# Graph layer with experts: the second edge list is ranked beside the first buckets of the in-direction, and its tiles are sorted in a burst per bucket

### What does this kernel compute?

```python
def conv(x, W, b, src, dst):
    msgs = (x @ W.T + b)[src]
    return segment_sum(msgs, dst) / maximum(count(dst), 1)

h = layernorm(x)                        # 6250 nodes x 256
inputs = concat(conv(h, W_in, b_in, src, dst), conv(h, W_out, b_out, dst, src))
gi, gh = inputs @ W_ih.T + b_ih, h @ W_hh.T + b_hh      # 100000 edges
r, z = sigmoid(gi_r + gh_r), sigmoid(gi_i + gh_i)
n = tanh(gi_n + r * gh_n)
x = x + (1 - z) * h + z * n
f = layernorm(x)
w, i = top_k(softmax(relu(f @ r_w1 + r_b1) @ r_w2 + r_b2), 2)
x = x + sum over the two chosen experts of softmax(w) * (three-layer expert)(f)
```

### Which lines change?

- The second list is no longer ranked ahead of the first sort. Its counts, bases and places are made in chunks during buckets 0 to 7 of direction 0, on VectorE and TensorE, in front of and between that bucket's visits.
- Its 784 tiles are sorted in buckets 8 to 48: ahead of each bucket's visits stands one burst of 5 groups of 4 tiles (`BURST = (5, 0)`), instead of 3 tiles in each visit. ScalarE makes two of each group's four slot rows and VectorE the other two.
- Of the first list 512 tiles are sorted instead of 480, and 272 are scattered instead of 304.
- The layernorm rows (`ln_rows` on ScalarE, `low_rows` on VectorE) are written between the turns of the first sort; a turn is 16 tiles.
- A bucket's place is worked out with two pairs of PSUM banks in turn, not four, since the visits need the others. The weight folding of TensorE is cut into two parts that stand in the middle and at the end of the first ranking.
- Direction 0 has 49 buckets instead of 50, and the expert weights are loaded from ScalarE's queue after the second ranking.

```diff
-SORTED_TILES = 480
+SORTED_TILES = 512
...
+FIRST_TURNS = 2
+ROW_TURNS = 3
+COUNT_CHUNKS = ((0, 4), (4, 7), (7, 10), (10, 13))
+PLACE_CHUNKS = (0, 5, 10, 14, 19, 23, 28, 32, 37, 41, 46, 50)
+SORT_BUCKET = 8
+BURST = (5, 0)
+TURN = 4
...
-            act.wait_ge(S["rows_scaled"], 1)
-            for s_ in range(LN_GROUPS):
-                ln_rows(s_)
...
+            first_columns(0, FIRST_TURNS)
+            act.wait_ge(S["rows_scaled"], 1)
+            for s_ in range(LN_GROUPS):
+                ln_rows(s_)
+                first_columns(FIRST_TURNS + s_ * ROW_TURNS, FIRST_TURNS + (s_ + 1) * ROW_TURNS)
...
+            def later_columns(r, first, last):
+                for g in range(first, last):
+                    act.wait_ge(S["sort_used"], r * (sum(BURST) * TURN) + (SORT_GROUPS + g + 1))
+                    act.sem_inc(S["turn"], 1)
+                    for i in ACT_TILES:
+                        slot_steps(1, r * (sum(BURST) * TURN * GROUP) + (g * GROUP + i),
+                                   slot_step[:, g % SETS * GROUP + i, :])
+
+            def bucket_columns(r, n_, limit=None):
+                first = n_ * sum(BURST)
+                ends = [min(e_, limit or e_) for e_ in (first, first + BURST[0], first + sum(BURST))]
+                later_columns(r, ends[0], ends[1])
+                spill_mean(r * TURN + (SORT_BUCKET + n_ - 1), (n_ + 1) % 2)
+                later_columns(r, ends[1], ends[2])
...
-                def merge(k, pair, m):
-                    e.copy_predicated(two(position), two(slot_step[:, onehot_at + k, 0:NS].bitcast(U16)),
-                                      pairs[pair][:, :, 0:HS]).then_inc(S["merged"], 1)
-                    v.wait_ge(S["merged"], m)
-
-                for b in range(4):
-                    onehot(slice(b, b + 1), b)
-                for h_ in range(PLACE_GROUPS):
-                    for b in (2 * h_ + 4, 2 * h_ + 5):
-                        if b < NB:
-                            onehot(slice(b, b + 1), b % 8)
-                    v.wait_ge(S["onehot_used"], u0 + COUNT_GROUPS + 3 + h_)
-                    for b in (2 * h_, 2 * h_ + 1):
-                        merge(b % 8, b % 4, d * NB + b + 5)
-                    if d == 1 and h_ in PLACE_LOW:
-                        low_rows(len(COUNT_LOW) + PLACE_LOW.index(h_))
+                for b in range(GROUP):
+                    onehot(b, b, iota_bucket)
+
+            def place_keys(d, first, last):
+                for b in range(first, last):
+                    if b + GROUP < NB:
+                        onehot(b + GROUP, (b + GROUP) % 8, iota_bucket)
+                    v.wait_ge(S["place_summed"], d * NB + b + 1)
+                    e.copy_predicated(two(position), two(slot_step[:, onehot_at + b % 8, 0:NS].bitcast(U16)),
+                                      pairs[b % 2][:, :, 0:HS]).then_inc(S["merged"], 1)
+                    v.wait_ge(S["merged"], d * NB + b + 3)
...
-            positions(0)
-            row_scales()
-            positions(1)
+                v.sem_inc(S["ranked"], 1)
+
+            payloads(0)
+            count_keys(0, 0, COUNT_GROUPS)
+            slot_counts(0)
+            slot_bases(0)
+            place_keys(0, 0, NB)
+            slots_and_rows(0)
...
-            def visit_tiles(d, at_, past, more=None):
-
-                if d == 0:
-                    v.wait_ge(S["node_onehot_used"], at_ + (OH + 1 - SETS))
+            def later_groups(r, first, last):
+                for g in range(first, last):
+                    v.wait_ge(S["sort_used"], r * (sum(BURST) * TURN) + (SORT_GROUPS + g + 1))
                     v.sem_inc(S["turn"], 1)
-                    if more is not None:
-                        visit_sort(at_ * VISIT_TILES + more, VISIT_TILES, at_)
-                    for i in range(VISIT_TILES):
-                        visit_sort(at_ * VISIT_TILES + past + i, i, at_)
-
-            def decode(d):
+                    for i in range(GROUP):
+                        buf = g % SETS * GROUP + i
+                        sort_step(1, r * (sum(BURST) * TURN * GROUP) + (g * GROUP + i), i, row_word[:, buf, :],
+                                  slot_step[:, buf, :])
...
+            first_groups(0, FIRST_TURNS)
+            row_scales()
+            for s_ in range(LN_GROUPS):
+                first_groups(FIRST_TURNS + s_ * ROW_TURNS, FIRST_TURNS + (s_ + 1) * ROW_TURNS)
+                low_rows(s_)
+            payloads(1)
+            decode_rows(0)
+            decode_receivers(0)
...
+            def rank_bucket(j, before, after):
+                begun = first_onehots(0, j, j % 2)
+                before()
+                if j:
+                    mean_a(j - 1, (j - 1) % 2, (j - 1) // 2)
+                more_onehots(begun)
+                after()
+
+            def sort_bucket(r, n_, limit=None):
+                first = n_ * sum(BURST)
+                ends = [min(e_, limit or e_) for e_ in (first, first + BURST[0], first + sum(BURST))]
+                begun = first_onehots(0, r * TURN + (SORT_BUCKET + n_), n_ % 2)
+                later_groups(r, ends[0], ends[1])
+                mean_a(r * TURN + (SORT_BUCKET + n_ - 1), (n_ + 1) % 2, r * (TURN // 2) + (SORT_BUCKET + n_ - 1) // 2)
+                more_onehots(begun)
+                later_groups(r, ends[1], ends[2])
...
-            bucket_a(0, True)
-            for n_ in range(4):
-                with v.Fori(SPLIT_PAIRS[n_], min(SPLIT_PAIRS[n_ + 1], NB // 2 - 1)) as r:
-                    for k in (1, 0):
-                        next_bucket(r * 2 + (2 - k), k, n_ < 3, r)
-                if n_ > 0:
-                    split_low(SPLIT_WEIGHTS[n_ - 1], SPLIT_WEIGHTS[n_])
-            next_bucket(NB - 1, 1, False, NB // 2 - 1)
-            mean_a(NB - 1, 1, NB // 2 - 1)
-            decode(1)
+            def count_chunk(n_):
+                count_keys(1, *COUNT_CHUNKS[n_])
+
+            def place_chunk(n_):
+                place_keys(1, PLACE_CHUNKS[n_], PLACE_CHUNKS[n_ + 1])
+
+            def last_count():
+                count_chunk(3)
+                slot_counts(1)
+
+            def last_place():
+                place_chunk(10)
+                slots_and_rows(1)
+                e.memset(bias_pack.bitcast(F32), 0.0).then_inc(S["bias_clear"], 1)
+
+            rank_bucket(0, lambda: count_chunk(0), lambda: count_chunk(1))
+            rank_bucket(1, lambda: count_chunk(2), last_count)
+            rank_bucket(2, lambda: slot_bases(1), lambda: place_chunk(0))
+            for j in range(3, SORT_BUCKET - 1):
+                rank_bucket(j, lambda: place_chunk(2 * j - 5), lambda: place_chunk(2 * j - 4))
+            rank_bucket(SORT_BUCKET - 1, lambda: place_chunk(9), last_place)
+            for part in range(3):
+                with v.Fori(part * TURNS // 3, (part + 1) * TURNS // 3) as r:
+                    for n_ in range(TURN):
+                        sort_bucket(r, n_)
+                if part > 0:
+                    split_low(part - 1, part)
+            left = LATER_GROUPS - TURNS * TURN * sum(BURST)
+            for n_ in range(TURN):
+                sort_bucket(TURNS, n_, left)
+            begun = first_onehots(0, BUCKETS - 1, 0)
+            mean_a(BUCKETS - 2, 1, (BUCKETS - 2) // 2)
+            more_onehots(begun)
+            decode_rows(1)
+            mean_a(BUCKETS - 1, 0, (BUCKETS - 1) // 2)
+            decode_receivers(1)
...
+            place_keys(0, 0, NB // 2)
+            pe.wait_ge(S["fold_in"], 11 * 16)
+            fold_weights(0)
+            place_keys(0, NB // 2, NB)
+            pe.wait_ge(S["fold_done"], 1)
+            fold_weights(1)
...
-                    if d == 0:
-                        for i in range(VISIT_TILES):
-                            ins = sort_tile(at_ * VISIT_TILES + (past + i), i, at_)
...
-            bucket_sum(0, 0, 0, True)
-            for first, last, more in ((0, MORE // 2, True), (MORE // 2, NB // 2 - 1, False)):
-                with pe.Fori(first, last) as r:
-                    for k in (1, 0):
-                        bucket_sum(0, r * 2 + (2 - k), k, more)
-            bucket_sum(0, NB - 1, 1)
-            pe.wait_ge(S["node_onehot_used"], OH + VISITS)
-            pe.sem_inc(S["sort_summed"], 1)
+            def rank_bucket(j, before, between):
+                before()
+                bucket_sum(0, j, j % 2, between=between)
+
+            def sort_bucket(r, n_, limit=None):
+                first = n_ * sum(BURST)
+                ends = [min(e_, limit or e_) for e_ in (first, first + BURST[0], first + sum(BURST))]
+                later_groups(r, ends[0], ends[1])
+                bucket_sum(0, r * TURN + (SORT_BUCKET + n_), n_ % 2, between=lambda: later_groups(r, ends[1], ends[2]))
+
+            def count_chunk(n_):
+                count_keys(1, *COUNT_CHUNKS[n_])
+
+            def place_chunk(n_):
+                place_keys(1, PLACE_CHUNKS[n_], PLACE_CHUNKS[n_ + 1])
+
+            def first_place():
```

(164 more changed lines are left out.)

225 lines of the change are left out of this document (84 added, 141 removed).

### What did one profiled run look like?

The page is one execution under the profiler, slowest core; times in us unless marked ns, Lnnn a source line. Parts: engine busy times, 40 slices in busy tenths (PEclk is TensorE's granted clock), DMA queues, the critical chain, the costliest instruction groups (busy, mean ns, idle before and its releaser), DMA issues. The chain is left out here.

```text
span 3103.2 us, 66046 instructions
## 1 busy us (share of the span) xinstructions
PE 2490.8 (80%) x14384; PEld 1530.5 (49%) x14385; DVE 1868.6 (60%) x5716; ACT 923.1 (30%) x1582; POOL 2181.1 (70%) x2133
## 2 busy tenths in 40 slices
PE   5658999788887888888885888888878888588895
PEld 2324555444444444444443555555555555377774
DVE  8897777666665655656554766666666766622221
ACT  6225666322222222222221211121111211144443
POOL 0477776477777777777767777777777777267775
PEclk9989999899999999999996999999999999699998
DMA  5130000333333333333333444444444444135553
GB/s 165 51 102 1 0 1 6 124 107 105 108 107 104 106 107 106 100 107 104 106 90 107 129 129 129 129 129 124 126 122 129 129 129 130 42 66 79 81 79 52
DMA packets 177150, 298.22 MB, mean 96 GB/s; under 512 B 50755, under 2 KB 122436, under 8 KB 177094
## 3 DMA queue, kind: packets, MB, share of 16 engines
q0 software_dynamic: 105536, 234.04, 29.2%
q10 hardware_dynamic: 44790, 35.90, 3.6%
q1 hardware_dynamic: 26768, 27.70, 2.8%
HBM read 255.56 MB, written 41.93 MB: 96 GB/s over the span
## 5 line engine op out<-in xcount | busy, mean ns | idle before, releaser
L436 POOL DMA_INDIRECT ring<-split_rows,live x782 | 797.0, 1019 | 286.5 <-issue 236.7
L436 POOL DMA_INDIRECT over<-split_rows,gather_row x782 | 773.1, 989 | 256.7 <-issue 231.7
L1614 PE MATMUL bank<-over,over 128*128 (+1 forms) x5048 | 912.8, 332 | 11.3 <-DVE over L989 5.3
L1614 PEld LDWEIGHTS bank<-over,over 128*128 (+1 forms) x5048 | 490.9, 98 | 366.6 <-issue 135.7
L397 POOL DMA_INDIRECT list<-sort,sort x304 | 318.5, 1048 | 204.5 <-DVE sort L974 106.7
L1687 PE MATMUL bank<-over,dense 128*128 x976 | 284.1, 393 | 160.2 <-SPq L529 83.6
L1687 PE MATMUL bank<-ring,dense 128*128 x980 | 277.0, 384 | 126.6 <-issue 56.5
L1688 PE MATMUL bank<-ones_col,dense 128*128 128x1 f16 x1956 | 326.8, 167 | 0.0
L619 ACT ACTIVATE over<-live,live 128x788 f16 x245 | 222.2, 946 | 289.4 <-PE bank L1614 179.6
L611 ACT ACTIVATE hi_mean<-bank,inv_count 128x256 f32<-128x256 f32 x99 | 47.0, 475 | 772.0 <-DVE inv_count L1107 521.7
L619 ACT ACTIVATE over<-live,sort 128x788 f16<-128x788 f16 x240 | 215.1, 944 | 153.2 <-PE bank L1614 105.1
(11 more groups left out here) (306 smaller groups left out, 3598.3 us busy)
## 6 DMA issues: line engine op xcount, KB each, us to landing
norm<-in_x SPq DMA_DIRECT2D x20, 640.0 KB, 4.4
ring<-split_rows,live POOLq DMA_INDIRECT x782
over<-split_rows,gather_row POOLq DMA_INDIRECT x782, 3.0
split_rows<-over SPq DMA_DIRECT2D x10, 640.0 KB, 3.4
in_edge_means<-dense ACTq DMA_DIRECT2D x50, 128.0 KB
dense<-in_x ACTq DMA_DIRECT2D x50, 128.0 KB
dense<-in_edge_means ACTq DMA_DIRECT2D x50, 128.0 KB
out<-dense ACTq DMA_DIRECT2D x25, 256.0 KB, 2.5
```

Source lines behind the costliest of these rows:

```text
L436: g.indirect_dma_start(out=rings[d][:, i % ring_slots[d], :], out_offset=None, in_=table[:], in_offset=bass.IndirectOffsetOnAxis(ap=gather ...
L1614: ins = t.matmul(bank[h][:, 0:HS + 1], rows_(half), slots(h), start=False, stop=False, skip_group_check=True)
```

### How long did it take before?

| | |
|---|---|
| median of 3 runs | 3105.09 us (3104.58 to 3108.71) |
| the profiled execution | 3104.88 us |
| its span | 3103.2 us |
| PE (TensorE matmul) busy | 2490.8 us, 80% |
| PEld (weight loads) busy | 1530.5 us, 49% |
| DVE (VectorE) busy | 1868.6 us, 60% |
| ACT (ScalarE) busy | 923.1 us, 30% |
| POOL (GpSimd) busy | 2181.1 us, 70% |
| mean granted clock | 0.943 |

### What was predicted before the run?

Three successive stretches bound the kernel: VectorE's ranking, TensorE's sorting, GpSimd's gathers. From 3105: -80 for the earlier start, +25 (ranking 5, burst and ring 20), -5 for the gap, giving 3045 us, between 3012 and 3085.

### What happened to the run time?

The edit cost 4.6% of the run time.

The change made the kernel slower: 3249.05 us (median of 4 runs, 3248.74 to 3252.61) against 3105.57 us for the kernel before, a ratio of 1.0463 (95% interval 1.0445 to 1.0481). The profiled execution of the new kernel has a span of 3246.9 us, 143.7 us more than before.

The account below looks back on a forecast made before the run.

Parts of the forecast that it names:

- The earlier start: Before direction 0's gathers: ranking leaves the serial path, so the first gather goes out near 499 instead of 579.3: -80 us.
- The burst and the ring: In 41 buckets, a 13.4 us burst frees no slot of the 16-tile ring: 0.5 us per bucket, +20 us.
- The rival that it named: Burst and ring take turns in 41 buckets: 23.5 instead of 21.1 us each, kernel 3118 us; chance of slower 0.07.
- The ranking in eight buckets: Second list's ranking on VectorE beside eight buckets' gathers, near the 21.1 us of 16 gathers: about 5 us lost.
- the forecast's bound: VectorE in eight buckets: ranking at most 125.0 us, 15.6 per bucket, beside 3.5 us of visit one-hots and the means.
- The gap between the directions: The 20.1 us between the two gather stages loses about 5 us, since the second sort ends before the last bucket.

### Why was the prediction wrong?

The forecast was 3045 us, between 3012 and 3085, with 0.9 on faster. The kernel took 3249.05 us, 4.6% more than before.

**The main cause.** Ahead of each bucket's visits stands a burst of 20 sorted tiles, and behind it a ring that is one batch too short. From bucket 8 on a bucket took 26.3 us (1076.6 us for 41) instead of 21.1, about 212 us in all. A bucket has 16 tiles, as many as the ring; but its rows begin inside a batch that it shares with the bucket before, so it visits five batches, and the code doesn't free the shared one at the last visit (`visit(hi, False)`). That batch sits in the ring over the burst, three new ones fit beside it, and the fifth is fetched only when the first visit after the burst has freed four slots: in a bucket read from the trace those gathers began at 1023.27 us and the last visit could begin at 1031.30, 8.0 us later, while TensorE had run out of other visits at 1026.9. So GpSimd stands still at the end of the burst (215.5 us from bucket 8 on, 24.3 of them one stop before its visits) and TensorE at the end of the visits (183.5 us for landed rows). With a ring of five batches and nothing else changed but the room for it, the kernel took 3082.82 us: 166 of the 212 us came back. With the burst cut in two, three groups in front and two before the last visit, it took 3083.21 us.

**The earlier start, forecast at -80 us: right.** The first gather went out at 501.5 instead of 579.3 us. The first sort ended at 470.4 (forecast 470), the last scatter began at 493.1 (forecast 487), and the list's reload took the rest. The layernorm rows between the sort's turns cost nothing that can be seen: TensorE was busy for 347.6 of those 349.1 us.

**The burst and the ring, forecast at +20 us: the step that failed.** It measured +212 us. The forecast saw that no slot is freed for 13.4 us, compared the ring's 16 tiles with the bucket's 16 and called it just enough, 0.5 us per bucket. It added up busy times (13.4 + 5.4 = 18.8 us against 21.1) and didn't follow one batch through the cycle: freed, fetched, landed, used. The rival that it named, that burst and ring take turns, is what happened, but at 26.3 instead of its 23.5 us per bucket, and it was given far too small a chance; its sum of 3118 us also leaves out the forecast's own 5 us for the ranking.

**Length or place of the burst?** Its place, at this length. The same unbroken burst of five groups, moved to just before the last visit, gave 3117.17 us, 132 us less, since the last batch lands while it runs. The forecast for that run was 3050. Two things had not been seen ahead, both counted from 740 to 1560 us: TensorE's new wait of 87.9 us for one-hots that VectorE makes only after its rows for the burst, of which 32.5 us reach GpSimd, and gathers of 1.116 us instead of 1.018. Over that kernel's burst stage (648 gathers, 717.9 us busy) the longer gathers add up to about 58 us (an estimate from these figures), against 41.0 us of waits for slots. No run made a burst in front shorter and left the rest in place. In the bucket read from the trace the burst took 15.4 us and all up to the next burst 11.5, so one of at most about 9.6 us would have fitted into 21.1 (an estimate from these figures).

**The ranking in eight buckets, forecast at +5 us: too small.** 197.2 us from the first gather to the end of bucket 7 against 169 at the pace of before, so about +28 us. VectorE had less to do than the forecast's bound (135.3 us busy in 197.2, 16.9 per bucket against 15.6 + 3.5 and the means), but the places are a chain over two engines that the visits cut into: VectorE waited 23.3 us for TensorE's sums, TensorE 27.0 us for VectorE's copies in that stretch, and GpSimd 25.4 us for slots. With the places left out it took 176.6 us, at a granted clock of 0.64 against 0.78, so the clock is not what made it long.

**The gap between the directions, forecast at -5 us: -18.8.** The first 96 columns of the second list are decoded as soon as the last bucket's one-hots are made, and no longer after its mean; the next gather followed 1.2 instead of 20.0 us after the last.

**The clock.** The granted clock of the burst stage was 0.87, against 0.98 in direction 0 before, and after a wait of 4.57 us TensorE's matmuls went at 0.6 instead of 0.38 us: the granted clock was 0.50 from 1004.4 to 1010 us, the lower of the two levels, 1.2 GHz, and 1.00 from 1012 us on, after TensorE had worked without a pause. The Trainium skill (TensorE: Matmul & The Clock Gate, "Part 1: The HAM clock gate") says that an array left idle falls to half its clock and comes back only after sustained work; the trace agrees, 0.59 against 0.38 us for the same matmul. It makes the waits dearer, a burst of 15.56 instead of 13.61 us in the buckets compared. Between the burst stages of the changed kernel and of the one with the ring of five batches lie 165.7 us, and 63 of them are longer matmuls (849.7 against 786.5 us busy for the same 4889). But it doesn't make the waits: with that ring alone, and TensorE's work as it was, GpSimd's waits in each bucket went and the clock came back to 0.94.

**What stays open.** About 45 us of the burst stage remain with the split burst or the longer ring (909.6 and 910.9 us against some 865 at the pace of before). Part of it is one stop of GpSimd before bucket 8's visits, 17.8 and 22.4 us: ScalarE issues the loads of the expert weights ahead of its first slot row there. No run moved these loads. The other part is the gathers: from 740 to 1560 us GpSimd has next to no wait for slots (2.3 and 3.0 us), but one gather takes it 1.077 and 1.083 us instead of 1.018. The excess stands in the gathers that ran beside VectorE's wide one-hots for the burst or its visit one-hots (1.144 and 1.155 us on average, 1.061 in the kernel before); those that ran beside neither took 0.947, 0.949 and 0.945. Whether these operations are the cause wasn't tried.

### What carries over to other kernels?

A ring is sized in whole batches that must be in it at once, not in tiles per round: count the batches that a round touches, with the one that is shared with the round before and freed late among them, and follow one slot through freed, fetched, landed, used before trusting a sum of busy times. Where a long piece of other work must stand in the loop, put part of it where the consumer would wait for its last batch, or give the ring one batch more; here either one was worth 5% of the kernel. Moving work off a serial stretch (78 us earlier here) is only worth what the stretch that takes it in leaves of it.

### What did the runs show of the hardware?

- A gather of 128 rows of 1 KB landed 2.8 us after its issue (median, 2.7 to 4.2) in direction 0. The Trainium skill (DMA: Bandwidth & Descriptors, "Anatomy of one DMA — SWDGE (gpsimd) path") puts most of a small transfer's time into a fixed part of about 2.0 us that is mostly the wait for the write's receipt; for 128 KB its fit gives 2.3 us, an estimate, a little under the 2.8 us measured.
- With the second list empty, where by the code its gathers all name the same table row, a gather of direction 1 landed after 21.7 us (median, 7.8 to 37.2) and the DMA engines were 95% busy at 91 GB/s; in direction 1 of the changed kernel, with real indices, it landed after 2.8 us and they were 44% busy at 127 GB/s. That they name the same row was read from the code, not measured.
